# A six-layer local-attention stack: a table load, a gate and an addition change their places in two engines' orders

### What does this kernel compute?

```python
def local_attention(q, k, v):        # windows of 32 tokens, each sees itself and the one before
    ...
    sim = jnp.einsum('bhwie,bhwje->bhwij', bq, bk2) * QK_SCALE
    sim = jnp.where(mask, -jnp.finfo(sim.dtype).max, sim)
    attn = jax.nn.softmax(sim, -1)
    out = jnp.einsum('bhwij,bhwje->bhwie', attn, bv2)
    return out.reshape(b, h, n, d)

def attn_layer(x, Wqkv, qs, ksc, Wo):
    ...
    q = l2norm(q) * qs
    k = l2norm(k) * ksc
    ...
    q = q * cos * scale + rotate_half(q) * sin * scale
    k = k * cos * inv + rotate_half(k) * sin * inv
    out = local_attention(q, k, v)
    out = out.transpose(0, 2, 1, 3).reshape(b, n, INNER)
    return out @ Wo

def ffn_layer(x, g, bln, W1, b1, W2, b2):
    mu = x.mean(-1, keepdims=True)
    var = ((x - mu) ** 2).mean(-1, keepdims=True)
    xn = (x - mu) / jnp.sqrt(var + 1e-05) * g + bln
    hg = xn @ W1 + b1
    a, gate = jnp.split(hg, 2, -1)
    return a * jax.nn.gelu(gate, approximate=False) @ W2 + b2
```

### What does the change do?

Three moves of instructions within one engine's order, with no operation added or taken out. On ScalarE, the tiny activation that loads the exponential's table stands behind the two copies of the turned keys (act_turn_r 2 and 3) instead of ahead of them, and so directly ahead of the square of the sixth projection. On VectorE, the first gated product (dve_gate 0) stands ahead of the softmax sums (dve_sum), and the root's first guess, now a function of its own, stands behind the last addition (dve_down) instead of ahead of it.

```diff
--- before.py
+++ after.py
@@ -1390,13 +1390,16 @@
                 dve.wait_ge(self.r_ready, 4 * T - 4)
             dve.tensor_reduce(self.ss[:, t % 2, 8 * c:8 * c + 8], h3(self.sqh[:, c % 2, :]), X, ALU.add)\
                .then_inc(self.ss_done, 1)
-            if c == 3:
-                ss, y = self.ss[:, t % 2, :], self.gy[:, t % 2, :]
-                dve.wait_ge(self.ss_done, 5 * T + 4)
-                dve.tensor_scalar(ss, ss, 1e-24, -0.5, ALU.max, ALU.mult).then_inc(self.ss_done, 1)
-                dve.wait_ge(self.ss_done, 5 * T + 5)
-                dve.tensor_scalar(y.bitcast(I32), ss.bitcast(I32), -0.5, GUESS, ALU.mult, ALU.add)\
-                   .then_inc(self.guess, 1)
+
+        def dve_guess(self, dve, T):
+
+            t = T % self.TILES
+            ss, y = self.ss[:, t % 2, :], self.gy[:, t % 2, :]
+            dve.wait_ge(self.ss_done, 5 * T + 4)
+            dve.tensor_scalar(ss, ss, 1e-24, -0.5, ALU.max, ALU.mult).then_inc(self.ss_done, 1)
+            dve.wait_ge(self.ss_done, 5 * T + 5)
+            dve.tensor_scalar(y.bitcast(I32), ss.bitcast(I32), -0.5, GUESS, ALU.mult, ALU.add)\
+               .then_inc(self.guess, 1)
 
         def dve_tables(self, dve, l):
 
@@ -1783,11 +1786,11 @@
                     self.act_proj(act, T + 2, 4)
                 if end_of is not None:
                     self.act_gelu(act, end_of, 2)
-                if norm_of is not None or end_of is not None:
-                    self.act_table(act, ACT.Exp)
                 if turn:
                     self.act_turn_r(act, T + 1, 2)
                     self.act_turn_r(act, T + 1, 3)
+                if norm_of is not None or end_of is not None:
+                    self.act_table(act, ACT.Exp)
                 if lead:
                     self.act_proj(act, T + 2, 5)
 
@@ -1806,6 +1809,8 @@
                     self.dve_proj(dve, T + 1, 3)
                 if done is not None:
                     self.dve_down(dve, done)
+                if turn:
+                    self.dve_guess(dve, T + 1)
                 if here:
                     self.dve_max(dve, T)
                 if past:
@@ -1814,10 +1819,10 @@
                     self.dve_xf(dve, norm_of)
                 if lead:
                     self.dve_proj(dve, T + 2, 0)
+                if end_of is not None:
+                    self.dve_gate(dve, end_of, 0)
                 if here:
                     self.dve_sum(dve, T)
-                if end_of is not None:
-                    self.dve_gate(dve, end_of, 0)
                 if lead:
                     self.dve_proj(dve, T + 2, 1)
                 if end_of is not None:
```

### Where does the old version spend its time?

One profiled execution on the slowest core, in us unless ns is written; L12 is line 12 of the kernel. 1 busy time (PEld: TensorE's weight loads), 2 busy tenths in 40 slices (PEclk: granted clock), 3 DMA queues, 4 the chain that ended last, 5 costly groups with the idle time before them and its releaser, 6 DMA issues.

```text
span 2009.8 us, 42786 instructions
## 1 busy us (share of the span) xinstructions
PE 1660.6 (83%) x17607; PEld 1119.5 (56%) x17607; DVE 1281.4 (64%) x2378; ACT 883.5 (44%) x1640; POOL 637.3 (32%) x994
## 2 busy tenths in 40 slices
PE   3005277799777999899998999999987999999999
PEld 1002155477544656556656656656654677777676
DVE  5845775412757878688887888887863555555311
ACT  1033033223234656456555656556544455445332
POOL 0000021100227756656756656756740000000000
PEclk6556588799888999999999999999998999999999
DMA  3000002010023533342432443433311000000111
GB/s 93 20 4 12 3 0 60 11 32 24 0 78 94 139 101 99 93 104 80 126 101 75 128 104 87 121 100 94 87 40 43 1 1 1 1 1 1 32 32 32
DMA packets 73806, 113.40 MB, mean 56 GB/s; under 512 B 16086, under 2 KB 36156, under 8 KB 73582
## 3 DMA queue, kind: packets, MB, share of 16 engines
q1 hardware_dynamic: 72798, 110.43, 20.0%
q10 hardware_dynamic: 816, 0.24, 0.1%
HBM read 83.98 MB, written 27.50 MB: 55 GB/s over the span
## 4 chain that ended last, share of the span: by engine, by line
PE 61%; DVE 27%; ACT 5%; issue 5%; DMA 1%; DVEq 1%; ACTq 0%; POOL 0%; SPq 0%; POOLq 0%
PE PS L1343 7%; PE PS L1071 6%; PE PS L1062 6%; PE PS L2029 4%; PE PS L1532 4%; PE PS L1976 3%; PE PS L1998 3%; PE PS L1580 3%; PE PS L1446 3%; DVE st_t L1386 2%; DVE st_ss L1391 2%; DVE st_r L1378 2%; DVE al_hist L455 1%; PE PS L1472 1%; PE PS L1512 1%
## 5 line engine op out<-in xcount | busy, mean ns | idle before, releaser
L1419 POOL TENSOR_TENSOR st_r<-st_r,st_t 128x512 f32<-128x512 f32 x192 | 243.5, 1272 | 252.5 <-DVE st_t L1386 252.5
L1343 PE MATMUL PS<-st_wqkv,st_xs 128*128 128x512 f32 x576 | 302.0, 609 | 16.4 <-DVE st_xs L1593 9.9
L1434 POOL TENSOR_TENSOR st_r<-st_r,st_gy 128x512 f32<-128x512 f32 x192 | 196.6, 1055 | 3.8
L1378 DVE TENSOR_TENSOR st_r<-PS,st_rot 128x512 f32<-128x512 f32 x192 | 129.9, 676 | 90.1 <-ACT st_sqh L1362 89.8
L2091 ACT ACTIVATE la_p<-PS,la_nmx 128x589 f32<-128x589 f32 x128 | 95.1, 748 | 133.4 <-DVE la_nmx L2122 133.4
L2122 DVE TENSOR_REDUCE la_nmx<-PS 128x1 f32<-128x589 f32 x128 | 92.7, 766 | 91.6 <-PE PS L1984 91.6
L1362 ACT ACTIVATE st_sqh<-PS 128x512 f32<-128x512 f32 x192 | 114.3, 595 | 57.5 <-PE PS L1343 57.5
L1130 ACT ACTIVATE m_h<-PS 128x512 f32<-128x512 f32 x128 | 76.2, 598 | 141.4 <-PE PS L1062 141.3
L1155 DVE SCALAR_TENSOR_TENSOR m_y<-PS,m_g,m_y 128x128 f32<-128x128 f32 x112 | 31.5, 344 | 161.2 <-PE PS L1071 161.2
L1386 DVE TENSOR_TENSOR st_t<-PS,st_rot 128x512 f32<-128x512 f32 x192 | 130.7, 680 | 0.0
L1071 PEld LDWEIGHTS PS<-m_w,m_h 128*128 128x128 f32 x1024 | 121.6, 196 | 16.0 <-issue 16.0
(11 more groups left out here) (316 smaller groups left out, 3501.0 us busy)
## 6 DMA issues: line engine op xcount, KB each, us to landing
st_v_out<-st_v SPq DMA_DIRECT2D x48, 512.0 KB, 2.6
st_vv<-st_v_out SPq DMA_DIRECT2D x96, 256.0 KB, 4.0
st_vv<-st_v_out SPq DMA_DIRECT2D x96, 192.0 KB, 4.7
st_wqkv<-in_st_wqkv SPq DMA_DIRECT2D x18, 512.0 KB, 5.8
m_w<-in_m_w SPq DMA_DIRECT2D x32, 256.0 KB, 3.0
st_vv<-st_v_out SPq DMA_DIRECT2D x72, 64.0 KB, 1.9
st_wo<-in_st_wo SPq DMA_DIRECT2D x6, 512.0 KB
st_w<-in_st_w SPq DMA_DIRECT2D x6, 341.0 KB
```

What stands on the lines that cost most here:

```text
L1343: pe.matmul(PS[:, 2 + m % 2, :], self.xs[:, b, P * t:P * t + P], self.wqkv[:, l % 2, k, 512 * half:512 * half + 512], start=True, stop=Tru ...
L1378: dve.tensor_tensor(h3(self.r[:, t % 2, c, :]), h3(ps), self.rot[:, k, 0, t, :].unsqueeze(1) .broadcast_to([P, 8, D2]), ALU.mult)
L1419: pool.tensor_tensor(r, r, self.t2[:, c % 2, :], ALU.add).then_inc(self.added, 1)
L1434: pool.tensor_tensor(r, r, y[:, 8 * c:8 * c + 8].unsqueeze(2).broadcast_to([P, 8, D2]), ALU.mult)\
```

### What were the times without the change?

| | before |
|---|---|
| median of 3 runs | 2013.47 us (2012.26 to 2022.57) |
| profiled execution, its own time | 2011.62 us |
| its span in the trace | 2009.8 us |
| TensorE (PE) busy | 1660.6 us, 83% |
| VectorE (DVE) busy | 1281.4 us, 64% |
| ScalarE (ACT) busy | 883.5 us, 44% |
| GpSimd (POOL) busy | 637.3 us, 32% |
| mean granted TensorE clock | 0.918 |
| table loads by act_table in the stack | 48, 1283 ns each |
| the two operations of the first guess | 0.76 us and 0.18 us |
| last addition and its two shifted copies | 0.74, 0.42 and 0.42 us |

### Did it help?

The kernel needs nearly the same time, 0.41% less.

The changed kernel takes 2012.36 us (median of 20 runs, 2004.03 to 2021.68). The kernel before, run beside it, takes 2020.38 us (median of 20 runs, 2011.64 to 2030.91; the 2013.47 us above was the median of its first three). The ratio is 0.9959, 95% interval 0.9942 to 0.9976: 0.41% faster, 8.3 us with 4.8 to 11.7 us as bounds (0.0041, 0.0024 and 0.0058 times 2020.38).

What follows compares the result with a forecast made beforehand. TensorE was taken to set the pace in the six layers, its idle time being the possible win. 12 norm-and-gate pairs x (0.65 - 0.1) = 6.6 us off 2013.5 us gave 2006.9, predicted as 2007 us; range 1996 to 2014 us.

Steps and rivals of the forecast that it cites:

- three waits of TensorE: TensorE idle before second up-projection (12.6 us), scores (8.8 us) and first projection (4.9 us): 26.3 us, the ceiling.
- the wait before the scores: Scores behind the key copies: with the table load moved, copies start about 0.8 us earlier and scores gain 0.9 us.
- its delay of the last square: Square of the sixth projection, behind the moved load: starts about 0.75 us later, passed without slack to the first gate.
- The gate saves 1.4 us: Second up-projection: gate ahead of sum (1.21 us) and reciprocal (0.2 us); after the 0.75 us delay, 0.65 us left.
- the addition's gain of 0.9 us: Last addition passing two guess instructions gains 0.9 us; the load's delay of about 1 us eats it, 0.1 us lost.
- The strongest way to the other side: Guess about 2 us later delays GpSimd's root and scaling for query and key transposes; 12 places lose 1 us: 2018 us.
- VectorE and ScalarE close behind TensorE: In the six layers TensorE sets the pace, nine tenths busy or more, with the other two engines close behind.
- The sum: Whole launch: 12 norm-and-gate pairs x (0.65 - 0.1) = 6.6 us off 2013.5 us, giving 2006.9 us.

### Why the prediction held, and where it missed

The forecast was 2007 us against 2013.5 us, 0.3% faster, with three waits of TensorE put at 26 us and three quarters of that expected to be given back. Measured was 0.41% faster. The main cause is the first gate ahead of the softmax sums: moved alone it made the launch 0.66% faster (0.36 to 0.96%), by 1.33 us in each step with up-projections (a step is the time from one tile's first scores matmul to the next tile's), since TensorE stood idle 1.36 us before the second up-projection for a gate that had the 1.21 us sum in front of it. By the lengths of the steps, the gate and the moved guess together win 16.5 us, and the moved table load takes 10.5 us of them back; moved alone it made the launch 1.27% slower (0.63 to 1.91%). In the launch, the gate and the guess without the moved load were 0.65% faster against 0.41% with it, and these two intervals overlap.

- *The load behind the key copies wins the wait before the scores, and its delay of the last square eats the win.* Right. With the load moved alone, the step with the layer norm became 1.14 us shorter and the next one, with the up-projections, 1.52 us longer. The forecast said 0.9 us of wait and 0.75 us of delay; measured were 1.13 and 0.38 us. The delay was mis-sized because it was read from a single unit, one in which the key transposes came late, so that the load hid more of itself behind them: there the scores waited 0.61 us, while the mean of these waits was 0.88 us and an undisturbed unit has 1.01 us. For that one unit 0.75 us is a fair estimate; an undisturbed one measured 0.38 us.
- *The gate saves 1.4 us, less the 0.75 us delay, 0.65 us per pair of steps.* The mechanism was right, the term too small: 1.33 - 0.38 = 0.95 us.
- *In the addition step the load's delay of 1 us and the addition's gain of 0.9 us cancel, 0.1 us lost.* This step failed. Where no rotary tables are made, the load costs 0.72 us and the addition gains 0.82 us alone; together 0.29 us are won. Where they are made, the step grows by 1.18 us. The forecast had the later guess down only as a danger to the query and key transposes. What it did was put GpSimd's scaling over VectorE's table operations: in the changed kernel the four took 4.63 us together instead of 3.15 us. With the guess alone moved they took 4.43 us, with the table load alone moved 3.17 us, so it is the guess that does it. These 1.48 us are the whole difference between the two kinds of unit, -0.29 + 1.48 = +1.19 us against a measured 1.18 us. Over five layers that is 7.4 us, about as much as the change gains in all.
- *The strongest way to the other side, the guess too late for the transposes, 1 us lost at 12 places.* The late guess did cost more than it won in some places, but through the tables, by 0.47 us with the guess alone moved, and in only five places; moved alone it left the launch where it was (0.13% faster, between 0.41% faster and 0.16% slower).
- *VectorE and ScalarE close behind TensorE.* In the six layers (690 to 1540 us) TensorE was busy 92% of the time, VectorE 78% and ScalarE 57%, less than GpSimd's 61%. ScalarE's load mattered by its place in the order and not by ScalarE's total.
- *The sum.* 0.65 - 0.1 = 0.55 us for each of 12 units was forecast, 6.6 us. Each pair of norm and up-projection step gave 0.3 us more than its 0.65 us, and the addition steps took 4.4 us over ten units where 1 us was expected; the two errors nearly offset each other, and the steps give 6.1 us. That the total came close is partly luck.

### What carries over to other kernels?

A wait that ends on one engine is won only if what was moved out of its way does not stand ahead of the next wait: here a 1.28 us load left the path of the scores and entered that of a square which VectorE took up the moment it was there. Before trusting such a sum, read it in several periods of the pipeline; one untypical unit made the delay twice too large. And when an operation moves in time, look at which operations on other engines it will lie beside, not only at who waits for it.

### What did the runs show of the hardware?

**VectorE and GpSimd side by side.** One table operation (128x256, two SBUF inputs) takes 0.42 us in the first layer, when GpSimd is idle, and up to 1.26 us under GpSimd's scaling (in the changed kernel 1.08 us for the first of the four and 1.26 us for the next); GpSimd's own four grow little, from 4.05 us where no tables are made to 4.59 us. The first operation of the guess, 128x32, shows the same: 0.76 us behind the start of a GpSimd addition, 0.18 us where GpSimd was idle. The Trainium skill, "SBUF — State Buffer", section "SBUF: two separate sides", states that a VectorE operation with two SBUF inputs and a GpSimd operation take their shared ports in turn, each for its whole length; the trace agrees, with 1.26 us close to one such operation plus most of a GpSimd one of 1.04 us.

**A table load with nothing behind it.** Each of the 48 loads lasts 1283 ns, and the next activation starts 0.01 to 0.02 us after its end (1155.85 + 1.28 = 1157.13, the next at 1157.14). The Trainium skill, "ScalarE: Activation LUTs", section "What ACT_TABLE_LOAD costs", gives 1283 ns as well, and about 1380 ns of draining on top of it. The first figure is met exactly; of the second nothing is to be seen in this kernel, neither behind the load nor ahead of it (in the kernel before one starts at 1158.34 us, 0.02 us after the end of the activation ahead of it), and the sums above hold without it.

**TensorE's clock after a long wait.** With the table load alone moved, three up-projection steps took 26.9 to 27.2 us instead of 25.6 us. Stretches of TensorE in one that did not and one that did (us, busy us, granted clock, DMA share, GB/s):

```profile
714.00:717.00 3.00, 0.87 (x5) 1.00 0.00 0
717.00:722.00 5.00, 5.00 (x75) 1.00 0.06 16
...
790.00:793.00 3.00, 0.87 (x5) 1.00 0.00 0
793.00:798.00 5.00, 5.00 (x69) 0.66 0.02 3
...
1297.00:1302.00 5.00, 4.97 (x31) 0.50 0.01 3
```

Both had stood idle 2.13 us; after it the first stayed at 2.4 GHz, and the second fell to 1.2 GHz for part of the next 5 us (a granted clock of 0.50 from 794 to 797 us), where the mixing matmuls of one step took 2.92 us instead of 1.95 us. In the kernel before, where this wait is at most 1.36 us, no such step was longer than 24.4 us, but for one of 25.45 us with a pause. So the longer wait for the gate seems to cost more than its own length, sometimes: 3 steps of 11 here. The last line follows a pause of 4.64 us in that run, in which TensorE waited for nothing that the profile shows; every trace has some of these pauses (in the changed kernel six within the scores, up to 3.9 us). Most stand before the same matmul of the same step in every trace, with other lengths: one, with 23 score matmuls of its tile still to come, lasted 0.38 us in the kernel before and 2.76 us in the changed one. The three steps (4.5 us) and this pause with the low clock after it (6.8 us on one step) fill most of the gap between the 11.5 us of the steps and the 25.1 us by which the stretch from first to last scores grew in this trace (875.0 to 900.1 us). Only one of the four runs was traced, so what the other three lost there is not shown, and where the pauses come from stays open.
